# Counting destinations by narrow slots: one comparison per tile with a scalar operand, in place of one comparison of 24 tiles

**Trace summary.** One profiled execution on the slowest core, in us unless ns is written; L12 is line 12 of the kernel. 1 busy time (PEld: TensorE's weight loads), 2 busy tenths in 40 slices (PEclk: granted clock), 3 DMA queues, 4 the chain that ended last, 5 costly groups with the idle time before them and its releaser, 6 DMA issues. The chain is left out here.

```text
span 2856.6 us, 34294 instructions
## 1 busy us (share of the span) xinstructions
PE 2275.7 (80%) x12138; PEld 883.5 (31%) x12138; DVE 1396.0 (49%) x2298; ACT 972.9 (34%) x1601; POOL 1765.4 (62%) x1850
## 2 busy tenths in 40 slices
PE   4677767767777778777777877787779999999989
PEld 4322212212222222222222222222234334344449
DVE  6422222353333333333333333333248988898968
ACT  4422222222222222222222222222235556566646
POOL 7777777777777777777777777777742222222210
PEclk9888888879998899889988888889879999999999
DMA  9677777768777777777767777777749999999956
GB/s 284 214 247 245 238 241 246 258 215 283 245 244 240 239 249 245 235 252 238 257 230 242 253 239 241 247 245 243 235 169 339 348 349 336 343 346 347 343 195 170
DMA packets 270622, 740.85 MB, mean 259 GB/s; under 512 B 46391, under 2 KB 98661, under 8 KB 270448
## 3 DMA queue, kind: packets, MB, share of 16 engines
q1 hardware_dynamic: 189152, 525.28, 51.6%
q0 software_dynamic: 78432, 212.46, 24.7%
q10 hardware_dynamic: 2864, 0.86, 0.1%
HBM read 501.63 MB, written 236.81 MB: 258 GB/s over the span
## 5 line engine op out<-in xcount | busy, mean ns | idle before, releaser
L618 POOL DMA_INDIRECT sums<-P_d,late x1581 | 1512.0, 956 | 483.5 <-issue 468.0
L1347 PE MATMUL psum<-late,sums 128*128 128x512 f32 x1660 | 937.6, 690 | 259.9 <-DVE sums L1048 248.4
L1048 DVE TENSOR_TENSOR sums<-psum,sums 128x1024 f32<-128x1024 f32 x396 | 483.8, 1222 | 1317.1 <-DMA sums<-P_d,late 1268.9
L706 ACT ACTIVATE sums<-sums 128x1024 f32<-128x1024 f32 x416 | 438.9, 1055 | 1518.3 <-DVE sums L1048 1510.9
L1347 PEld LDWEIGHTS psum<-late,sums 128*128 128x128 f32 x1660 | 316.6, 212 | 883.3 <-issue 468.4
L1290 PE MATMUL psum<-sums,ones 128*32 128x512 f32 x830 | 495.4, 682 | 6.7 <-ACT sums L706 6.7
L1091 DVE TENSOR_TENSOR late<-late,psum 128x1024 f32<-128x1024 f32 (+1 forms) x407 | 482.2, 1212 | 34.1 <-DMA late<-m_d 32.5
L1291 PE MATMUL psum<-sums,ones 128*32 128x512 f32 x830 | 495.4, 682 | 0.0
L1292 PE MATMUL psum<-sums,ones 128*32 128x512 f32 x830 | 495.3, 682 | 0.0
L1293 PE MATMUL psum<-sums,ones 128*32 128x512 f32 x830 | 495.3, 682 | 0.0
L647 POOL TENSOR_TENSOR late<-dst_f,iota 128x384 f32<-128x384 f32 (+1 forms) x139 | 115.3, 830 | 377.6 <-PE psum L1459 373.5
(11 more groups left out here) (206 smaller groups left out, 1990.9 us busy)
## 6 DMA issues: line engine op xcount, KB each, us to landing
m_d<-sums SPq DMA_DIRECT2D x415, 512.0 KB
late<-m_d SPq DMA_DIRECT2D x406, 512.0 KB, 5.4
sums<-in_ea_main SPq DMA_DIRECT2D x103, 512.0 KB
sums<-P_d,late POOLq DMA_INDIRECT x1581
P_d<-sums SPq DMA_DIRECT2D x24, 512.0 KB, 3.2
nodes<-in_x SPq DMA_DIRECT2D x24, 256.0 KB, 6.6
late<-in_x SPq DMA_DIRECT2D x24, 256.0 KB, 3.2
out<-late SPq DMA_DIRECT2D x24, 256.0 KB, 2.5
```

The source lines that it names most:

```text
L618: pool.indirect_dma_start(out=m_s[s][0:r, k * L:(k + 1) * L], out_offset=None, in_=P1_d, in_offset=bass.IndirectOffsetOnAxis(ap=idx[0:r, G ...
L706: act.activation(q_s[g % Q_SLOTS][0:r, 0:w], m_s[g % M_SLOTS][0:r, 0:w], ACT.Square).then_inc(s_q, 1)
L1048: dve.tensor_tensor(m_s[s][0:r, 0:w], ps_m[place_m[g]][0:r, 0:w], m_s[s][0:r, 0:w], ALU.add).then_inc(s_m, 1)
L1347: ins = pe.matmul(ps_m[place_m[g]][:, 2 * i * L:2 * (i + 1) * L], ea[:, i * P:(i + 1) * P], W1c[:, :], start=True, stop=g not in xg_no, sk ...
```

**Timings so far.**

| | before |
|---|---|
| median of 3 runs | 2862.91 us (2860.04 to 2866.8) |
| profiled execution | 2858.51 us, span 2856.6 us |
| TensorE matmul busy | 2275.7 us (80%) |
| GpSimd busy | 1765.4 us (62%) |
| VectorE busy | 1396.0 us (49%) |
| ScalarE busy | 972.9 us (34%) |
| mean granted TensorE clock | 0.903 of full speed |

**Computes.**

```python
h = relu(batch_norm(concat([h[src], u[src], edge_attr]) @ W1 + b1))
ssum = segment_sum(h, dst, num_segments=N)
cnt = segment_sum(ones(E), dst, num_segments=N)
agg = ssum / maximum(cnt, 1)[:, None]
h2 = relu(batch_norm(concat([h, u, agg]) @ W2 + b2))
out = x + relu(h2 @ W3 + b3)
```

**Change tried.** The comparison of 24 tiles in one operation, with two broadcast operands of 24 x 32 elements, becomes one operation per tile: the 32 numbers are compared with a scalar operand per partition, the tile's column of destinations. The same values are written to the same places, and the semaphores are unchanged.

```diff
@@ -1002,8 +1002,8 @@
                         dve.tensor_scalar(slot_row[:, i, 0:NH], iota[:, 0:NH], slot_hi[:, s:s + 1], None, ALU.is_equal)
                 if q < COUNT_STEPS:
                     a, n = sets_of(q)[0] * SG * GT, sum(tiles_of_set(s) for s in sets_of(q))
-                    dve.tensor_tensor(near[:, 0:n, :], dst_f[:, a:a + n].unsqueeze(2).to_broadcast([P, n, SPAN]),
-                                            iota[:, 0:SPAN].unsqueeze(1).to_broadcast([P, n, SPAN]), ALU.is_equal)
+                    for i in range(n):
+                        dve.tensor_scalar(near[:, i, :], iota[:, 0:SPAN], dst_f[:, a + i:a + i + 1], None, ALU.is_equal)
                 if q == 0:
                     ins = dve.memset(ps_near, 0.0)
                 else:
```

**Outcome.** New time over old: 0.9963, so close to no change.

The changed kernel took 2850.73 us (median of 8 runs, 2847.13 to 2853.32), the kernel before, run beside it, 2860.39 us (8 runs, 2855.28 to 2866.99). The ratio is 0.9963, with a 95% interval from 0.9952 to 0.9975: it is faster by 9.7 us, where 224 us slower was forecast.

What follows compares the result with a forecast made beforehand. GpSimd's indirect-DMA issues were taken to set the length of the stage that gathers table rows. Holds by scalar comparisons, 70 x 3.2 = 224 us, made the forecast 3085 us, range 2866 to 3140; with VectorE's extra hidden and no holds, 2865 us.

Steps and rivals of the forecast that it cites:

- 224 us slower: Whole kernel: 70 count steps, each losing 3.2 us as scalar comparisons hold GpSimd; slower by over 0.2% given 0.82.
- GpSimd's issues, one each 1.26 us without a wait for data, set the stage's length: Stage gathering table rows: GpSimd never waits for data or buffers, so any delay of it goes straight to the end.
- VectorE's longer steps alone stay hidden: Count steps: VectorE's added time fits in its idle time, 853.1 us before L1048, so alone doesn't move the end.
- 2.5 forecast: Count step on VectorE: 24 comparisons of 0.14 us, 3.4 us, replace one 0.95-us operation, 2.5 us more.
- scalar comparisons in a row hold GpSimd out: Count steps: a row stops GpSimd about 0.65 us into its issue, without letting it in between comparisons; 3.2 us a step.
- one held issue of the kernel before: GpSimd issue at 1335.80 took 1.45 us, not 0.95; read as held by two scalar comparisons, 1336.37 to 1336.95.
- the longest hold: Row of 24 comparisons with those beside it: 4.4 us long, catching GpSimd after 0.6 us on average, 3.8 us lost a step.
- the two-operand operation's innocence: Old 768-element comparison on VectorE: claimed not to hold GpSimd, since the issue at 1144.57 ran beneath it in 0.95 us.
- the same page's rule on tensor_scalar: Skill's SBUF page: tensor_scalar in a two-port mode holds GpSimd out; the prediction said the trace agrees, by 0.50 us.
- 70 steps of 3.2 us of hold: Count steps: 3.8 us lost each, less what is lost already and something for gaps, taken as 3.2 us; 224 us.
- a chance of 0.03: Whole kernel: probability given to its being faster by over 0.2%; within 0.2% had 0.15.

**Why the prediction was wrong.**

**The main cause.** The old comparison of 24 tiles read two operands from SBUF. When GpSimd started an issue of its indirect DMA while VectorE was running that comparison, the issue stood until the comparison ended, and ended 0.82 us behind it; an issue of 0.95 us thus took up to 1.75 us. GpSimd sets the length of this stage, so each such hold went straight to the end. The change removed the two-operand comparison, and with it the holds: what issues took over 0.95 us fell from 11.8 to 0.9 us in sum (640 to 1975 us), and the time by 9.7 us. With the old operation left as it was, but its second operand in PSUM, the sum was 0.8 us and the kernel gained about as much, 11.5 us (2845.04 against 2856.5 us); this isolates the second SBUF operand. The time follows the sum upwards too: with the old operation moved to the end of the step the sum was 26.9 us, and the kernel took 2872.69 against 2854.93 us.

**What was right.** The prediction had it that GpSimd's issues, one each 1.26 us without a wait for data, set the stage's length, and that VectorE's longer steps alone stay hidden. Both hold: a step's comparisons went from 0.95 to 3.66 us, 2.7 us more (2.5 forecast), and no issue waited for them.

**The step that failed.** The prediction said that scalar comparisons in a row hold GpSimd out, and that the two-operand operation does not. It was the other way round. The prediction read one held issue of the kernel before (start 1335.80, end 1337.25) against the two scalar comparisons that end a count step, the pair at L1013, which end 0.30 us before it (1336.95). It left out the operation in front of them, which the same timeline of the kernel before shows:

```profile
1335.49 0.94 DVE L1005 TENSOR_TENSOR late<-dst_f,iota 128x768 bf16<-128x768 f32 x1
```

This ends at 1336.43, 0.82 us before the issue's end. In that kernel the two readings can't be told apart by such a case, since the pair always ends 0.52 or 0.53 us behind the two-operand operation. With the two-operand operation put behind the pair (the kernel of 2872.69 us) they come apart: an issue from 1772.12 to 1773.76 ends 0.82 us behind the two-operand operation (1772.94) and 1.69 us behind the pair (1772.07). The row of 24 scalar comparisons, by the prediction the longest hold, held nothing that can be seen: the 0.9 us above are all that the issues of the changed kernel took over 0.95 us.

**The counter-example that wasn't one.** For the two-operand operation's innocence the prediction gave an issue that ran beneath it in 0.95 us. That issue started at 1144.57, the operation at 1144.92: the issue was first. Over the whole trace of the kernel before, 53 issues start beneath the two-operand operation; of the 30 with more than 0.13 us of it still to come, 29 end 0.82 or 0.83 us behind it, and one that started within 0.01 us of it was not held. Those 29 took 10.9 us over 0.95 us in sum, and the change gained 9.7. Another, with a different distance between the starts:

```profile
1314.91 0.95 DVE L1005 TENSOR_TENSOR late<-dst_f,iota 128x768 bf16<-128x768 f32 x1
...
1315.46 1.23 POOL L618 DMA_INDIRECT sums<-P_d,late  x1 [0.30 <-issue]
```

1314.91 + 0.95 + 0.82 = 1316.68, and the issue ends at 1316.69.

**The rule of the skill.** The Trainium skill, "SBUF — State Buffer", in the section on who interferes with whom, says that a VectorE instruction with two SBUF inputs contends with a GpSimd instruction that reads SBUF, and, in "SBUF: two separate sides", that whichever starts first keeps the pair of SBUF ports that the two engines share for its whole instruction. The trace agrees with the first: issues, which take their row numbers from an SBUF tile, were held with two SBUF operands (959 ns mean), and not with one in PSUM (946 ns). It agrees with the second where VectorE was first. Where the issue was first no wait of VectorE shows: 55 of the full two-operand operations in the kernel before began while an issue ran, and took 0.94 to 0.97 us; the other 14 took 0.94 to 1.00 us. The prediction had put the same page's rule on tensor_scalar to the held issue; the rows of the changed kernel, with 24 such operations in a row beside issues of 0.95 us, do not bear that out, and no run shows in which mode these operations ran.

**The size.** The 224 us were 70 steps of 3.2 us of hold by a row of comparisons. No such hold was measured; a two-operand operation of 32 columns in place of the row's first or last comparison did not bring one about (2844.55 and 2844.73 us against 2854.93 us for the kernel before). What was really to be priced was the hold already there, which the prediction put at nothing for the operation that went: 10.9 us in the old trace. With that operation cut into two halves, what issues took over 0.95 us was 6.8 us in sum, and the kernel took 2851.62 against 2856.5 us, 4.9 us less. The prediction gave a faster kernel a chance of 0.03 and no mechanism; the one that made it faster was not among its cases.

**What to carry to other kernels.**

Where GpSimd issues indirect DMAs without a pause, count VectorE's operations with two SBUF operands as a cost to GpSimd: up to nearly the operation's length for each issue that starts beneath it (0.80 us for the 0.95-us operation here). In this kernel one operation with a scalar operand per tile, or a second operand in PSUM, took that cost away, the first although VectorE itself works longer; two halves took away less than half of it (the sum of the holds fell from 11.8 to 6.8 us). When a stall in a trace is put down to an operation, check it against the ends of all operations around it and against which side started first, over many cases: a constant distance (here 0.82 us) points to the cause only if it isn't shared by a neighbour that always follows.

**What the runs showed of the hardware that was not expected.**

In the changed kernel it is VectorE's operations that wait. A comparison of 32 columns starts 0.146 us behind the one before it and takes 231 ns at the median, but up to 496 ns, as its line by source shows (min/median/max in ns):

```profile
L1006 DVE TENSOR_SCALAR late<-iota,dst_f x1661: 221/231/496, 635.9 to 1940.0; 128x32 bf16<-128x32 f32 x185
```

In the step shown above the comparison that started at 1103.51 ended at 1103.94, when the issue of 1102.98 ended; the one behind it took 0.31 us, and the next ones 0.24 us again. Counted over the whole trace, 281 of the 1661 comparisons started 0.45 to 0.71 us into an issue and took over 0.30 us; each of them ended within 0.06 us behind that issue's end. The scalar comparisons that end a step rose from 341 ns in the mean, in the kernel before, to 365:

```profile
L1013 DVE TENSOR_SCALAR late<-iota,late 128x128 f32<-128x128 f32 x139 | 41.5, 341 | 0.0
```
```profile
L1013 DVE TENSOR_SCALAR late<-iota,late 128x128 f32<-128x128 f32 x139 | 44.4, 365 | 0.0
```

So scalar comparisons and the last 0.3 us of an issue do get in each other's way, and GpSimd came off almost free: its longest issue from 640 to 1975 us took 0.99 us. VectorE lost little by it: the next comparison mostly started 0.15 us behind all the same, and a full row of 24 took 3.59 to 3.79 us. Which property of the scalar comparison makes it wait was not tried.
